# Head 0's maxima added to its scores by matrix products; positions of heads 8 to 11 made later and in pieces

**Trace summary.** How to read it: one execution, slowest core, us unless ns; L and a number is a source line. 1 busy time by engine, 2 the same in 40 slices (tenths; PEclk the granted TensorE clock), 3 DMA queues, 4 the chain that set the end, 5 groups by cost and what they waited for, 6 DMA issues and landing times.

```text
span 150.7 us, 3852 instructions
## 1 busy us (share of the span) xinstructions
PE 135.7 (90%) x1471; PEld 110.4 (73%) x1473; DVE 91.7 (61%) x233; ACT 85.2 (57%) x203; POOL 60.0 (40%) x113
## 2 busy tenths in 40 slices
PE   6956499999798799999999999998998999999993
PEld 2433178898677678888888888775775899988992
DVE  0799945836565959776678676332478986810010
ACT  0499624987047184876679777678816283215300
POOL 8449681899995424255662700000005006000000
PEclk9999959999999659999999999999999999999999
DMA  5990999785499441456442000001400000030011
GB/s 153 288 173 1 225 210 205 193 224 169 137 255 257 132 141 62 123 169 204 145 154 85 1 5 3 5 0 18 145 0 0 4 0 0 0 104 4 0 52 52
DMA packets 9362, 15.45 MB, mean 103 GB/s; under 512 B 3152, under 2 KB 6464, under 8 KB 9344
## 3 DMA queue, kind: packets, MB, share of 16 engines
q0 software_dynamic: 2752, 7.91, 22.4%
q1 hardware_dynamic: 5488, 6.55, 15.4%
q10 hardware_dynamic: 1104, 0.74, 2.2%
HBM read 6.04 MB, written 0.79 MB: 45 GB/s over the span
## 4 chain that ended last, share of the span: by engine, by line
PE 68%; ACT 12%; DVE 11%; issue 3%; DMA 3%; ACTq 1%; SPq 0%; DVEq 0%
PE bank L949 18%; PE bank L1174 10%; PE bank L1077 6%; PE bank L1109 5%; PE bank L1045 5%; DVE nm L862 5%; PE bank L973 4%; PE bank L1050 3%; PE bank L1065 3%; DMA x_sb<-x 3%; ACT relb_hi L647 2%; PE bank L1116 2%; PE bank L1161 2%; PE bank L1158 2%; ACT shared L620 2%
## 5 line engine op out<-in xcount | busy, mean ns | idle before, releaser
L862 DVE TENSOR_REDUCE nm<-bank 98x2 fp32r<-98x392 f32 (+1 forms) x72 | 39.1, 597 | 15.1 <-PE bank L1051 8.4
L704 ACT ACTIVATE probs<-bank 98x392 f32<-98x392 f32 (+1 forms) x72 | 31.0, 486 | 15.6 <-ACT nm_row L685 6.4
L394 POOL DMA_DIRECT2D augk<-qk_hi x24 | 11.8, 492 | 20.4 <-PE bank L1085 14.7
L1077 PE MATMUL bank<-augq,augk 128*98 128x196 f32 x96 | 19.2, 285 | 0.4 <-ACT probs L704 0.4
L575 POOL TENSOR_TENSOR x_sb<-x_sb,rows 128x192 f32<-128x192 f32 x8 | 4.7, 616 | 37.2 <-DVE xn L448 37.2
L1045 PE MATMUL bank<-augk,augq 127*98 127x196 f32 x96 | 17.8, 276 | 0.1
L1174 PE MATMUL bank<-probs,shared 128*128 128x192 f32 x96 | 16.1, 326 | 0.0
L1174 PEld LDWEIGHTS bank<-probs,shared 128*128 128x128 f32 x96 | 15.7, 190 | 0.2
L730 ACT ACTIVATE shared<-bank,cols 128x512 f32<-128x512 f32 x12 | 8.0, 689 | 11.8 <-PE bank L949 11.8
L949 PE MATMUL bank<-tok,fc_hi_w 128*128 128x256 f32 (+1 forms) x48 | 13.5, 347 | 0.8 <-DVE tok L785 0.5
L1077 PEld LDWEIGHTS bank<-augq,augk 128*98 128x98 f32 x96 | 12.9, 174 | 1.4 <-ACT probs L704 0.7
(11 more groups left out here) (100 smaller groups left out, 259.5 us busy)
## 6 DMA issues: line engine op xcount, KB each, us to landing
augk<-qk_hi POOLq DMA_DIRECT2D x24, 76.2 KB, 2.3
augq<-qk_hi SPq DMA_DIRECT2D x24, 64.0 KB, 2.5
augk<-c_keys POOLq DMA_DIRECT2D x1, 1525.0 KB, 12.6
augq<-rel_hi SPq DMA_DIRECT2D x16, 64.0 KB, 3.1
augq<-rel_lo POOLq DMA_DIRECT2D x16, 64.0 KB, 3.0
augk<-qk_lo POOLq DMA_DIRECT2D x12, 76.2 KB, 2.3
augq<-qk_lo SPq DMA_DIRECT2D x12, 64.0 KB, 2.5
probs<-w_fc SPq DMA_DIRECT2D x1, 576.0 KB, 4.1
```

The lines of the kernel that those rows point to most:

```text
L394: eng.dma_start(to.bitcast(F32), of.bitcast(F32)).then_inc(moved, 16)
L704: nc.scalar.activation(e[0:rows_, at], ps[0:rows_, 0:at.stop - at.start], ACT.Exp, scale=HD ** -0.5).then_inc(drained[b], 1)
L862: nc.vector.tensor_reduce(to, src.rearrange("p (s k) -> p s k", s=2), AX, ALU.max, negate=True).then_inc(drained[b], 1)
L1077: ins = nc.tensor.matmul(ps[0:HALF, half * GRID:(half + 1) * GRID], part(k, u, half), q[:, u * IMG:u * IMG + GRID], start=True, stop=True)
```

**Starting point.**

| what | value |
| --- | --- |
| time, median of 3 runs | 153.6 us (152.15 to 155.93) |
| profiled execution: its own time | 152.48 us |
| profiled execution: its span | 150.7 us |
| PE busy | 135.7 us (90%) |
| DVE busy | 91.7 us (61%) |
| ScalarE (ACT) busy | 85.2 us (57%) |
| GpSimd (POOL) busy | 60.0 us (40%) |
| maxima on DVE, L862, x72 | 39.1 us, 597 ns each |
| exponentials on ScalarE, L704, x72 | 31.0 us, 486 ns each |
| score products on PE, L1077, x96 | 19.2 us, 285 ns each |

**Computes.**

```python
h = layer_norm(x, ln1_g, ln1_b)
win = window_partition(h)                       # pads, windows of 14 x 14
q, k, v = split(win @ qkv_w + qkv_b)            # 12 heads of 16
attn = (q * HD ** -0.5) @ k.T
attn += rel_h[:, :, :, :, None] + rel_w[:, :, :, None, :]   # q . Rh, q . Rw, the positions
attn = softmax(attn)
x = x + window_unpartition(attn @ v) @ proj_w + proj_b
m = layer_norm(x, ln2_g, ln2_b)
return x + gelu(m @ fc1_w + fc1_b) @ fc2_w + fc2_b
```

**Patch.** Head 0's maxima are no longer gathered into a row and moved. `score_with_maxima` adds them to the scores in PSUM, by products of a broadcast column of `nm` with an identity matrix; `nm` gets a third buffer for it. Head 0's scores are interleaved with the maxima of heads 0 to 2 from the fourth maximum on, instead of from the ninth. The positions of heads 8 to 11 are made after unit 4 of head 1 and after unit 4 of head 2, instead of around head 0's scores, and each is taken off in two pieces per engine at the steps that `REL_STEPS` names. The banks of the products with v are zeroed before the list. The three filler products behind head 0's gathering are gone.

```diff
--- before.py
+++ after.py
@@ -82,12 +82,14 @@
 UNITS = B + 2
 PV_AT = 2
 PV_PARTS = 3
-WARM_FIRST, WARM, WARM_HEADS, WARM_MAXROW = 20, 5, 2, 3
+WARM_FIRST, WARM, WARM_HEADS = 20, 5, 2
 
 
 V_FIRST, V_BEFORE = 5, (2, 3, 5)
 BLOCKS_BY_IMAGE = 4
 LEAD = 2 * UNITS
+REL_STEPS = {(1, 4): [("relb", 0)], (1, 5): [("place_hi", 0, 0)], (2, 1): [("place_lo", 0, 0), ("place_hi", 0, 1)], (2, 4): [("place_lo", 0, 1), ("relb", 1)],
+             (2, 5): [("place_hi", 1, 0)], (3, 1): [("place_lo", 1, 0), ("place_hi", 1, 1)], (3, 4): [("place_lo", 1, 1)]}
 RING = 6
 
 COL_LN1, COL_LN2, COL_QK, COL_V, COL_FC1 = 0, 4, 8, 8 + NT, 10 + NT
@@ -155,7 +157,7 @@
         relb_hi, relb_lo = sb("relb_hi", [128, T], F32R), sb("relb_lo", [128, T], F32R)
         shared = sb("shared", [128, 2 * MB * 512])
         probs = sb("probs", [128, 2, P_ALL])
-        nm = sb("nm", [HALF, 2, 3, B], F32R)
+        nm = sb("nm", [HALF, 3, 3, B], F32R)
         ident_r = sb("ident_r", [HALF, HALF], F32R)
         nm_row = sb("nm_row", [B, 2, IMG], F32R)
         stats = sb("stats", [128, TT, 6])
@@ -210,31 +212,24 @@
 
 
         maxima = [[("max", *divmod(k, UNITS))] for k in range(NH * UNITS)] + [[], []]
-        for n in range(NH):
-            maxima[UNITS * (n + 1) + (1 if n else -1)].append(("maxrow", n, 0))
+        for n in range(1, NH):
+            maxima[UNITS * (n + 1) + 1].append(("maxrow", n, 0))
         values = [("v", c, k) for c in range(B) for k in range(2)]
         steps, at = values[:V_FIRST], 0
         for n in range(NH):
             for u in range(UNITS):
                 k = UNITS * n + u
-                ahead = min(LEAD + k + min(k // 3, 2), UNITS + 3 + 2 * k)
+                ahead = min(LEAD + k + min(k // 3, 2), 4 + 3 * k)
                 steps += sum(maxima[at:ahead], [])
                 at = ahead
-                if n == 0 and u == 0:
-                    for k, s in zip(V_BEFORE, values[V_FIRST:]):
-                        steps.insert(steps.index(("max", 0, k) if k < UNITS else ("maxrow", 0, 0)), s)
-                    steps.insert(steps.index(("maxrow", 0, 0)) + 1, ("warm", 0, 0))
-                if n == 0 and u == 0:
-                    steps.append(("relb", 0))
                 steps.append(("score", n, u))
-                if n == 0 and u == 4:
-                    steps.append(("relb", 1))
                 if n and u == PV_AT:
                     steps += [("pv", n - 1, k) for k in range(PV_PARTS)]
+                steps += REL_STEPS.get((n, u), [])
                 if n == NH - 2 and u < 2 * (NT - 1):
                     steps.append(("turn", u // 2, u % 2))
-        for e in range(2):
-            steps.insert(steps.index(("maxrow", e + 1, 0)) + 1, ("place", e))
+        for k, s in zip(V_BEFORE, values[V_FIRST:]):
+            steps.insert(steps.index(("max", 0, k)), s)
         steps += [("pv", NH - 1, u) for u in range(PV_PARTS)] + [("turn", NT - 1, k) for k in range(2)]
         kinds = {"v": "v", "max": "spare", "maxrow": "spare", "turn": "spare", "score": "score", "pv": "pv"}
         banks = {"v": (2, 3, 4), "spare": (0, 1, 7), "score": (2, 3, 4), "pv": (5, 6)}
@@ -242,7 +237,7 @@
         for s in steps:
             if s[0] == "relb":
                 take(s, banks["pv"][s[1]])
-            elif s[0] not in ("warm", "place") and (s[0] != "pv" or s[2] == 0):
+            elif s[0] not in ("place_hi", "place_lo") and (s[0] != "pv" or s[2] == 0):
                 k = kinds[s[0]]
                 take(s, banks[k][count[k] % len(banks[k])])
                 count[k] += 1
@@ -429,6 +424,14 @@
 
         def move_rel_lo(eng, n, d):
             move_rel(eng, rel_lo_moved, n, d, ROW_LO[d], rel_lo, relb_lo)
+
+        def maxima_of(n):
+
+            return n % 2 if n else 2
+
+        def rows_of_maxima(n):
+
+            return (n + 1) // 2 if n % 2 else n // 2
 
         def pace(eng, n):
 
@@ -674,14 +677,14 @@
                         last = nc.scalar.copy(v[0:keys, 3 * c + m, :, 0:HD],
                                               ps[0:keys, (m % 2) * C:(m % 2 + 1) * C].rearrange("p (h d) -> p h d", d=HD))
                     last.then_inc(drained[b], 1)
-                elif s[0] == "place":
-                    for d in range(2):
-                        rel_hi_part(("relb", s[1]), rows_b(d), relb_hi[rows_b(d)], d, s[1], relb_hi_done)
+                elif s[0] == "place_hi":
+                    _, e, d = s
+                    rel_hi_part(("relb", e), rows_b(d), relb_hi[rows_b(d)], d, e, relb_hi_done)
                 elif s[0] == "maxrow":
                     n = s[1]
                     ps = arrive(act, s)
-                    if n >= 2:
-                        act.wait_ge(nm_loaded[n % 2], 16 * (n // 2))
+                    if n >= 3:
+                        act.wait_ge(nm_loaded[n % 2], 16 * (rows_of_maxima(n) - 1))
                     nc.scalar.copy(nm_row[:, n % 2], ps[0:B, 0:IMG]).then_inc(drained[b], 1)
                     read(act, s)
                     act.dma_start(augq[ROW_MAX:ROWS, n % RING].bitcast(F32),
@@ -847,26 +850,31 @@
                             nc.vector.scalar_tensor_tensor(qk_lo[:, i, T:], zeros, qk_bias(i), qk_hi[:, i, T:],
                                                            ALU.add, ALU.subtract).then_inc(pad_lo_done, 1)
                     rel_lo_part(key, rows_a(d), rel_lo[rows_a(d), d], rel_hi[rows_a(d), d], d, e, rel_hi_done, 2 * e + d + 1).then_inc(drained[turn[key][0]], 1)
+            def zero_pv(k):
+                pv_bank, m = turn[("pv", k, 0)]
+                dve.wait_ge(drained[pv_bank], m - 1)
+                nc.vector.memset(bank[pv_bank][:, 0:IMG], 0.0).then_inc(pv_zeroed, 1)
+
+            zero_pv(0)
+            zero_pv(1)
             for s in steps:
                 b, _ = turn.get(s, (None, 0))
                 if s[0] == "max":
                     _, n, u = s
                     ps = arrive(dve, s)
-                    if n >= 2 and u == 0:
+                    if n >= 3 and u == 0:
                         arrive(dve, ("maxrow", n - 2, 0))
                     if u < B:
-                        src, to = ps[0:HALF, 0:2 * GRID], nm[:, n % 2, 0:2, u]
+                        src, to = ps[0:HALF, 0:2 * GRID], nm[:, maxima_of(n), 0:2, u]
                     else:
                         k = 2 * (u - B)
-                        src, to = ps[0:STRIP], nm[0:STRIP, n % 2, 2, k:k + 2]
+                        src, to = ps[0:STRIP], nm[0:STRIP, maxima_of(n), 2, k:k + 2]
                     nc.vector.tensor_reduce(to, src.rearrange("p (s k) -> p s k", s=2), AX, ALU.max, negate=True).then_inc(drained[b], 1)
-                elif s[0] == "place":
-                    for d in range(2):
-                        last = rel_lo_part(("relb", s[1]), rows_b(d), relb_lo[rows_b(d)], relb_hi[rows_b(d)], d, s[1], relb_hi_done, 2 * s[1] + d + 1)
-                    pv_bank, m = turn[("pv", s[1], 0)]
-                    last.then_inc(drained[pv_bank], 1)
-                    dve.wait_ge(drained[pv_bank], m - 1)
-                    nc.vector.memset(bank[pv_bank][:, 0:IMG], 0.0).then_inc(pv_zeroed, 1)
+                elif s[0] == "place_lo":
+                    _, e, d = s
+                    last = rel_lo_part(("relb", e), rows_b(d), relb_lo[rows_b(d)], relb_hi[rows_b(d)], d, e, relb_hi_done, 2 * e + d + 1)
+                    if d:
+                        last.then_inc(drained[turn[("relb", e)][0]], 1)
                 elif s[0] == "turn":
 
                     _, i, k = s
@@ -1056,20 +1064,55 @@
 
                 s = ("maxrow", n, 0)
                 ps = claim(pe, s)
-                if n == 0:
-                    pe.wait_ge(ident_rounded, 1)
                 for u in range(UNITS - 2, UNITS):
                     read(pe, ("max", n, u))
                 for m in range(3):
                     first, keys = SPAN[m]
-                    ins = nc.tensor.matmul(ps[0:B, first:first + keys], nm[0:keys, n % 2, m], ident_r[0:keys, 0:keys], start=True, stop=True)
+                    ins = nc.tensor.matmul(ps[0:B, first:first + keys], nm[0:keys, maxima_of(n), m], ident_r[0:keys, 0:keys], start=True, stop=True)
                 fill(s, ins)
 
+            def score_with_maxima(u):
+
+                s = ("score", 0, u)
+                q, k = augq[0:ROW_MAX, 0], augk[0:ROW_MAX, 0]
+                if u == 0:
+                    pe.wait_ge(ident_rounded, 1)
+                ps = claim(pe, s)
+                if u < B:
+                    for half in range(2):
+                        nc.tensor.matmul(ps[0:HALF, half * GRID:(half + 1) * GRID], part(k, u, half), q[:, u * IMG:u * IMG + GRID],
+                                         start=(half == 0), stop=False, skip_group_check=True)
+                    read(pe, ("max", 0, u))
+                    to = ps[0:HALF, 0:2 * GRID].rearrange("p (k h n) -> p k h n", k=2, h=2)
+                    ones = ident_r[:].unsqueeze(1).to_broadcast([HALF, 2, HALF])
+                    for half in range(2):
```

(32 more changed lines are left out.)

**Forecast.** From 34 to 59 us a chain between PE and DVE binds, not the work of either; 2.5 us idle plus 3.0 us clock less 0.9 us added work gives 4.6 us, so 149.0 us, range 146.3 to 151.8.

**After the run.** New time over old: 1.0355, so slower.

The changed kernel takes 158.27 us (median of 4 runs, 158.05 to 158.58) against 154.31 us of the kernel before (4 runs). The ratio is 1.0355, with a 95% interval of 1.0262 to 1.0447: it is slower by 3.5%. Medians here are over all runs of a kernel, while ratios leave out runs in which the chip was in a slower state, so the two can differ: the medians are 4.0 us apart, and the ratio stands for more than 5 us. The profiled execution took 158.58 us with a span of 156.8 us, against 150.7 us before.

The account below looks back on a forecast made before the run.

Parts of the forecast that it names:

- Head 0's gathering and its row leave the path: Before head 0's first score product, 3.5 us after the gathering: adding maxima by products removes gathering and row from the path.
- the 4.6 us that I had put on the whole change: Total gain on PE's path: 2.5 us idle time plus 3.0 us from the clock, less 0.9 us added work.
- The later heads follow by their maxima, so PE's idle time of 2.5 us goes: Idle time on PE, 0.95 us before head 0's gathering and 1.6 us before the product at 49.91, goes: 2.5 us.
- Without the gap of 1.58 us, 5.9 us at half clock run at full clock and give back 3.0 us: PE's stretch behind the gap before the product at 49.91: 5.9 us at clock 0.50, at full clock, give back 3.0 us.
- The work of the positions moves at next to no cost: Taking off heads 8 to 11's positions, 1.8 us on DVE per half, falls in pieces into DVE's free time, nearly free.
- The added products cost 0.9 us net: Head 0 on PE: 16 products add 1.4 and 0.6 us; gathering (0.38) and three fillers (0.75) go; net 0.9 us.
- The other side, a new gap on PE and the half clock again, at 154.5 us: Head 1's row and pieces on DVE and ScalarE open a PE gap; half clock returns: 154.5 us; no chance of its own.

**Why the prediction was wrong.**

**The main cause.** The change took away the work that lay over the transfer of head 1's row of maxima, at a time when the DMA engines were full. The row, 4 KB, was issued at 43.9 us behind 768 KB of fc1 weights and among the moves of later heads, and took 7.0 us to land, with a DMA share of 1.02. The kernel before issues it only 1.5 us later (45.4), but comes to head 1's first score product at 52.06 us, since the second half of the positions and DVE's work on them lie in between. In the changed kernel PE stood idle for 2.4 us, and its granted clock was at half in 10.2 us around this wait and in 3.4 us more later, against 6.8 us before. With those loads issued later and nothing else changed, the row landed within 4.0 us, PE did not wait, the clock was low for 3.5 us, and the kernel took 153.8 us instead of 158.3; the ratio to the kernel before was 1.0027 (0.9978 to 1.0075). The same edit to the kernel before changed nothing (1.0008, interval 0.9968 to 1.0047). With the loads left where they were and the positions put back over the transfer, the wait was gone too, and the kernel took 154.75 us. Behind this stands a second cost, which kept even the kernel with the later loads from a gain: the positions of heads 8 to 11, which had filled waits, stand in full on PE's path in heads 1 and 2, with 1.7 us of new waits around them and in head 3.

Point by point:

- *Head 0's gathering and its row leave the path.* Right. Its first score product started at 37.6 us instead of 42.05. With the fc1 loads out of the way, head 1's unit 4 started 4.5 us earlier than before. That this is near the 4.6 us that I had put on the whole change is chance: the 4.0 us of positions, which the kernel before makes ahead of that unit, had only moved behind it, and that kernel took as long as the one before.
- *The later heads follow by their maxima, so PE's idle time of 2.5 us goes.* This is the step that failed. I took the wait for head 0's row to be gone with that row, and never priced the wait for head 1's. In the kernel before PE does not wait for that row, since positions and DVE's work on them lie over the transfer; with both away it was next on the path. Idle time up to head 4 grew from 3.35 to 5.8 us, of which 2.36 are this wait. Without it the 2.5 us would not have gone either: with the fc1 loads later PE did not wait for the row, and was idle for 3.26 us up to head 4, as new waits stood in place of the old ones. The trace of before had the warning: the DMA share is 0.95 from 46 to 50.4 us, where the row is under way in the changed kernel. The Trainium skill says (DMA: Bandwidth & Descriptors, "Issuing engines are not separate DMA queues") that transfers started by ScalarE, SyncE or GpSimd run on the same 16 DMA engines and interleave. The trace agrees: ScalarE's 4 KB row took 7.0 us beside the transfers that GpSimd and SyncE had issued, with the engines' share at 1.02.
- *Without the gap of 1.58 us, 5.9 us at half clock run at full clock and give back 3.0 us.* Wrong in the changed kernel: PE was busy 11.2 us at the low clock instead of 6.8. The clock fell at 46.1 us, when PE had been busy for 7.45 of the 7.9 us since 38, and before the wait for the row began at 48.6. So the wait did not start this low stretch, and I had read too much into the one gap ahead of the low stretch in the trace of before. With the fc1 loads later a part of the term came: 3.5 us at the low clock.
- *The work of the positions moves at next to no cost.* Wrong. I had priced only the taking off, and kept the making as unchanged work of PE. In the kernel before, leaving out 14 of 16 of its products gained 1.0% (152.5 us), as waits opened or grew in their place: 1.09 us for head 0's row, and DVE's grew from 1.58 to 3.12. In the changed kernel the same left out gained 6.1 us (152.2 us). In three kernels with the positions late, heads 1 to 4 took 19.1 us or more instead of 13.6: with the fc1 loads later, 4.0 us for making them and 1.7 us in waits, for ScalarE to free the bank (0.85) and for ScalarE and DVE, which have the pieces between their other work (0.30 and 0.54).
- *The added products cost 0.9 us net.* The net was near, by two errors. The eight wide products were put at 1.4 us, from the first pair of a head, which takes 0.36 us; a pair in the flow takes 0.19, so they cost 0.8. The eight small ones were put at 0.6 us and took 1.6: four in the padding 0.48, and in the strips the alternation of score and maximum took 1.31 us where the scores alone take 0.20. Net it is 1.2 us at the full clock. With head 0's products alone changed and the positions left where they were, the kernel took 154.75 us, 1.2% over before, and its clock was low for 10.2 us instead of 6.8.
- *The other side, a new gap on PE and the half clock again, at 154.5 us.* The right mechanism with the wrong size. It only cancelled the gains, so it stayed within 2% of before; it did not let idle time and the low clock grow beyond those of the kernel before, and they did. Slower by over 2%, which came, had a chance of 0.04.

The two costs are not additive. Moving the loads alone takes off all of the loss (4.5 us, ratio to the kernel before 1.0027), and leaving out most of the positions alone takes off more than that (6.1 us, ratio 0.9886). Both shorten the low clock as well: the second low stretch is gone in either.

**What stays open.** What starts a low stretch of the clock is not settled, and so it is open how much of the loss in clock belongs to the wait for the row. In the changed kernel the second one began 0.6 us after the second half of the positions, which had followed a wait of 0.86 us; with the fc1 loads later the same wait (0.85) and the same products were there, and the clock stayed at 1.00. The loss with the positions late and head 0 as before rests on one profiled run, of 155.4 us. No run kept the positions late and put other work over head 1's row.

**What to carry to other kernels.**

A step that looks costly may be filling a wait. Before it is moved, ask what PE would do in that wait without it, and whether the new place has a wait to put it in. When a transfer is taken off the path, find the next transfer of the same kind, and read the DMA share at the time at which it will now be issued; here a 4 KB row behind 768 KB of weights that nobody needed yet was late, and delaying the weights cost nothing in the kernel before (ratio 1.0008). A total of busy time that does not change says little when idle time is what the change trades.

**What the runs showed of the hardware.**

- The same transfer of a 4 KB row from ScalarE's queue took from 2.27 us (head 0's, in the kernel before without most positions) over 3.81 us (head 0's, positions late) to 6.99 us (head 1's, changed kernel). The DMA share in these stretches was 0.64, 0.79 and 1.02.
- The granted clock was 1.00 or 0.50 in all stretches that lay on one side of a step. The Trainium skill has the same two levels, 2.4 and 1.2 GHz (TensorE: Matmul & The Clock Gate, "What's actually happening"). At the low level a pair of score products took 0.33 us instead of 0.18, and the 16 products with v took 1.44 us instead of 0.79: less than twice in both.
- Products of 60 rows by 60 columns took 0.16 us each at full clock when a score and the product that adds its maxima to the same place alternated (8 in 1.31 us), against 0.05 each for four scores one after another. Every product has a weight load of its own in both cases, so the loads alone do not explain it; no run tells what does.
